# Third pieces on GpSimd, and gathers asked for group by group, in a graph-attention kernel

**Profile.** One profiled execution on the slowest core, in us unless ns is written; L12 is line 12 of the kernel. 1 busy time (PEld: TensorE's weight loads), 2 busy tenths in 40 slices (PEclk: granted clock), 3 DMA queues, 4 the chain that ended last, 5 costly groups with the idle time before them and its releaser, 6 DMA issues.

```text
span 17880.2 us, 481184 instructions
## 1 busy us (share of the span) xinstructions
PE 11544.5 (65%) x137166; PEld 9203.6 (51%) x137167; DVE 13475.3 (75%) x45850; ACT 9077.7 (51%) x30201; POOL 7486.8 (42%) x7093
## 2 busy tenths in 40 slices
PE   5976677767765535555553666777776666777775
PEld 3666666666654533333332665555554665555554
DVE  6777777777771118888888677888888667888888
ACT  0077777777763315555553233555555333555554
POOL 0077777777777763333331001333332001333332
PEclk9978877787776665555555787555555787555555
DMA  1000000000009965555554566444444566444444
GB/s 58 0 3 2 2 2 2 2 2 3 2 22 335 348 201 178 170 172 171 172 170 128 174 231 214 144 143 142 143 144 127 181 229 209 144 143 143 143 144 126
DMA packets 1085910, 2267.06 MB, mean 127 GB/s; under 512 B 280643, under 2 KB 683459, under 8 KB 959940
## 3 DMA queue, kind: packets, MB, share of 16 engines
q1 hardware_dynamic: 811716, 1842.86, 31.0%
q0 software_dynamic: 272384, 404.21, 8.4%
HBM read 1442.36 MB, written 804.09 MB: 126 GB/s over the span
## 4 chain that ended last, share of the span: by engine, by line
PE 26%; issue 25%; DVE 23%; POOL 12%; DMA 6%; DVEq 6%; ACT 1%; SPq 1%; POOLq 0%; ACTq 0%
POOL sorted_records L674 6%; PE bank L1836 6%; POOL arena L686 6%; PE bank L1760 5%; DMA arena<-tail_one_hots 5%; PE bank L1641 3%; PE bank L1802 3%; DVE arena L1433 3%; DVE arena L1427 3%; DVEq L1437 3%; DVE arena L1095 2%; DVE type_sum L1359 2%; DVE arena L1416 1%; DVE arena L1368 1%; PE bank L1779 1%
## 5 line engine op out<-in xcount | busy, mean ns | idle before, releaser
L707 POOL DMA_INDIRECT arena<-tail_rows,idx_c x2880 | 3026.5, 1051 | 8035.4 <-PE bank L1836 4411.5
L674 POOL DMA_INDIRECT sorted_records<-arena x3232 | 3459.4, 1070 | 1858.4 <-issue 958.9
L1836 PE MATMUL bank<-arena 128*128 128x65 bf16 x34560 | 2389.0, 243 | 2306.1 <-DVE arena L1433 2272.3
L1836 PEld LDWEIGHTS bank<-arena 128*128 128x128 bf16 x34560 | 1972.3, 129 | 3265.1 <-issue 1273.2
L831 ACT ACTIVATE arena<-arena,expo 128x65 f32<-128x65 f32 x11520 | 3036.1, 334 | 11.7
L1760 PE MATMUL bank<-arena 128*128 x34560 | 2129.3, 233 | 1225.4 <-DMA arena<-tail_one_hots 498.5
L748 ACT ACTIVATE arena<-arena 128x98 bf16<-128x98 bf16 x9696 | 2775.2, 374 | 0.0
L1760 PEld LDWEIGHTS bank<-arena 128*128 128x128 bf16 x34560 | 2026.8, 114 | 1328.2 <-issue 1298.6
L1368 DVE CUSTOM_DVE_ANT_0 arena<-bank,arena 128x512 bf16<-128x512 f32 x2880 | 1987.1, 690 | 477.7 <-PE bank L1802 323.8
L787 ACT COPY arena<-bank 128x256 f32<-128x256 f32 x2880 | 1078.0, 374 | 2275.2 <-PE bank L1760 2266.9
L1802 PE MATMUL bank<-lg_rows,pick 24*128 24x512 bf16 x2880 | 1715.3, 596 | 590.5 <-issue 579.6
(11 more groups left out here) (271 smaller groups left out, 18416.8 us busy)
## 6 DMA issues: line engine op xcount, KB each, us to landing
tail_rows<-arena SPq DMA_DIRECT2D x360, 1056.0 KB
arena<-tail_one_hots SPq DMA_DIRECT2D x240, 1024.0 KB, 7.2
arena<-head_one_hots SPq DMA_DIRECT2D x240, 1024.0 KB, 5.0
arena<-edge_one_hots SPq DMA_DIRECT2D x960, 256.0 KB, 2.7
arena<-tail_lo_rows SPq DMA_DIRECT2D x120, 1024.0 KB
tail_one_hots<-arena SPq DMA_DIRECT2D x120, 1024.0 KB, 10.4
arena<-head_lo_rows SPq DMA_DIRECT2D x120, 1024.0 KB, 6.6
head_one_hots<-arena SPq DMA_DIRECT2D x120, 1024.0 KB, 8.8
```

What stands on the lines that cost most here:

```text
L674: g.indirect_dma_start(out=rec_d, out_offset=bass.IndirectOffsetOnAxis(ap=dest8[k][:, s:s + 1], axis=0), in_=rec8[k][:, 4 * s:4 * s + 4], ...
L707: g.indirect_dma_start(out=gin[u * CH + k], out_offset=None, in_=rows_d, in_offset=bass.IndirectOffsetOnAxis(ap=idx_c[u % 2][:, k:k + 1], ...
L1836: ins = t.matmul(banks[5 + n % 2][:, 0:W0], edge_oh[n // 2][:, (n % 2 * R + r) * P:(n % 2 * R + r + 1) * P], cut, start=r == 0 and k == 0, ...
```

**Timings so far.**

- median of three runs: 17866.44 us (17863.63 to 17875.97)
- the profiled execution: 17881.92 us, span 17880.2 us
- TensorE matmul, busy: 11544.5 us (65%)
- VectorE, busy: 13475.3 us (75%)
- ScalarE, busy: 9077.7 us (51%)
- GpSimd, busy: 7486.8 us (42%)
- mean granted TensorE clock: 0.654 of full speed

**Reference program.**

```python
def agg(emb):
    a_input = jnp.concatenate([emb[head], emb[tail]], axis=-1)
    h = a_input @ fc_w.T + fc_b
    e = jnp.sum(h * rel_e, axis=-1)
    e = jnp.where(e > 0, e, LEAKY_SLOPE * e)
    m = jax.ops.segment_max(e, head, num_segments=N)
    ex = jnp.exp(e - m[head])
    denom = jax.ops.segment_sum(ex, head, num_segments=N)
    w = ex / denom[head]
    agg_emb = jax.ops.segment_sum(emb[tail] * w[:, None], head, num_segments=N)
    return agg_emb + emb
```

**Patch.** GpSimd makes the third pieces (`third`, moved word for word from VectorE's program). It gathers group n of chunk m+1 in slot n+1 of turn m (the last group in slot 0 of turn m+1), after the sums of group n of chunk m-3 are done; chunk 0 is gathered ahead of the loop. A helper `gathers` counts the gathers of each place of the ring, and the waits on them use it.

```diff
+        def gathers(p, u):
+            return (CHUNKS // RING + (1 if u == 0 else 0)) * p
...
+                def third(m, n):
+                    at_least(pool, g_mm, GB + CH * m + n - 1 if not first(m, 1) or n > 1 else 0)
+                    pool.wait_ge(rest_ready, GB + CH * m + n + 1)
+                    g.tensor_tensor(row_third[n % 2], row_rest[n % 2], upper(row_rest[n % 2]),
+                                    ALU.subtract).then_inc(third_ready, 1)
+
+                def fetch(m, n, u):
+                    if n == 0:
+                        pool.wait_ge(idx_c_ready, (CHUNKS + 1) * p + m + 1)
+                    if not first(m, RING):
+                        pool.wait_ge(g_mm, GB + CH * (m - 4) + n + 1)
+                    pool.sem_inc(lot_begun, 1)
+                    g.indirect_dma_start(
+                        out=gin[u * CH + n], out_offset=None, in_=rows_d,
+                        in_offset=bass.IndirectOffsetOnAxis(ap=idx_c[u % 2][:, n:n + 1], axis=0)).then_inc(gathered[u], 16)
+
                 def one(m, i, u):
                     at = Places(m, i, u)
                     for s in range(CH):
-                        if not at.valid(0):
-                            continue
-                        if s == 0:
-                            pool.wait_ge(idx_c_ready, (CHUNKS + 1) * p + m + 1)
-                            if not first(m, RING):
-                                pool.wait_ge(g_mm, GB + CH * (m - 3))
-                            pool.sem_inc(lot_begun, 1)
-                        for k in (s,) if s < CH - 2 else (CH - 2, CH - 1) if s == CH - 2 else ():
-                            g.indirect_dma_start(
-                                out=gin[u * CH + k], out_offset=None, in_=rows_d,
-                                in_offset=bass.IndirectOffsetOnAxis(ap=idx_c[u % 2][:, k:k + 1], axis=0)).then_inc(gathered[u], 16)
+                        if s and at.valid(0):
+                            fetch(m + 1, s - 1, (u + 1) % RING)
+                        elif s == 0 and not first(m, 1) and not last(m, CHUNKS + 1):
+                            fetch(m, CH - 1, u)
+                        lag, n = (3, s + 1) if s < 7 else (2, 0)
+                        if at.valid(lag):
+                            third(m - lag, n)
+                for n in range(CH):
+                    fetch(0, n, 0)
                 ring_loop(pool, one, 3)
...
# VectorE
-                def third(m, n):
-                    at_least(dve, g_mm, GB + CH * m + n - 1 if not first(m, 1) or n > 1 else 0)
-                    dve.wait_ge(rest_ready, GB + CH * m + n + 1)
-                    v.tensor_tensor(row_third[n % 2], row_rest[n % 2], upper(row_rest[n % 2]),
-                                    ALU.subtract).then_inc(third_ready, 1)
...
                             add(m - lag, n, at.ring(lag), tile)
-                        lag, n = (3, s + 1) if s < 7 else (2, 0)
-                        if at.valid(lag):
-                            third(m - lag, n)
                         go(s)
```

More of the change, by code:

```diff
@@ L1269, in index @@
                         back = (u - 2) % RING
-                        dve.wait_ge(gathered[back], 16 * CH * (RB + (i if u >= 2 else i - 1) + 1))
+                        dve.wait_ge(gathered[back], 16 * CH * (gathers(p, back) + (i if u >= 2 else i - 1) + 1))
                     v.tensor_copy(idx_c[u % 2][:], idx_g[:, bass.ds(m * CH, CH)]).then_inc(idx_c_ready, 1)
@@ L1305, in logits @@
                     b, n = u % 2, 0
-                    dve.wait_ge(gathered[u], 16 * CH * (RB + i + 1))
+                    dve.wait_ge(gathered[u], 16 * CH * (gathers(p, u) + i + 1))
                     if not first(m, 1):
@@ L1508, in head_phase @@
                 dve.wait_ge(added, GB + QG)
+                dve.wait_ge(gathered[0], 16 * CH * gathers(p + 1, 0))
             tail_phase(0)
@@ L1824, in sums @@
                     if n == 0:
-                        pe.wait_ge(gathered[u], 16 * CH * (RB + i + 1))
+                        pe.wait_ge(gathered[u], 16 * CH * (gathers(p, u) + i + 1))
                     if p == 0:
```

**Outcome.** The edit saved 1.1% of the run time.

The changed kernel takes 17663.76 us (median of four runs, 17652.73 to 17680.45), against 17865.03 us of the kernel before in the same comparison: a ratio of 0.9888, with a 95% interval of 0.9871 to 0.9905. That is 201 us less, about a quarter of the 760 us or so that were forecast.

A forecast was written before the change was run, and what follows sets the result against it. VectorE was taken to bound the head phases, with TensorE the next limit and GpSimd a close third; 360 turns times 2.1 us is 760 us, from 17866 to about 17110 us, range 16700 to 17720 us.

The forecast's parts named there:

- about 2.1 us a turn: All three head phases, 360 turns: somewhat over half of VectorE's 3.4 us a turn gained, 760 us in all.
- from busy time to a limit: Head-phase turns: VectorE leads; without the pieces it needs 16.0 us a turn, level with TensorE's 15.9, the next limit.
- the latency: Third piece on GpSimd: starts once the rest is there, past VectorE's addition of 276 ns, so its latency hardly grows.
- the wait named in the trace: Second head phase: TensorE's sums waited 131.7 us of 800, 3.7 us a turn, for the pieces, which puts them on the path.
- GpSimd's piece: Third piece on GpSimd: estimated 0.7 to 0.9 us, about twice VectorE's 424 ns, leaving GpSimd a close third.
- The way to the other side: GpSimd's piece takes 1.6 us or more, a turn 23.5 us, the time about 18330 us; chance of slower 0.19.
- The gathers: GpSimd's gathers move earlier but gain nothing, as no wait of VectorE or TensorE in the rows is for them.

**Why the prediction was wrong.**

**The main cause.** The forecast was about 2.1 us a turn in all 360 turns of the three head phases, some 760 us in all. From the first rest to the last, the first phase gave 222.7 us (1.86 us a turn); the second and third, of 120 turns each, gave 0.1 us each. There two effects of nearly the same size cancel. VectorE's freed time is worth little: with the sums freed from waiting for the piece, letting VectorE go through the 424 ns operation all the same or leaving it out made a difference of 133.6 us over both phases, 0.56 us of the 3.4 us a turn. And a piece that GpSimd makes and the sums wait for cost 237.7 us over the same phases, where waiting for VectorE's piece cost 101.7 us: 136.0 us more.

**The step that failed: from busy time to a limit.** The prediction took VectorE's work as the limit of a turn and TensorE as the next one, so that over half of the 3.4 us taken off VectorE would shorten every turn. But in the second phase VectorE was busy for 698.68 of 800 us, and the 22.2 us turn was never its work end to end. TensorE spreads a group's logits over the partitions, VectorE finds maxima and makes the rest, the piece is made, TensorE sums, and each waits for the other. After the change VectorE was busy for 612.08 us of the 800, and its idle time ahead of the maxima rose from 51.2 to 122.7 us, in waits for TensorE (41.8 to 77.5 us) and for ScalarE's masks (0.4 to 39.7 us). Even with pieces made for only two groups of a phase and the sums waiting for the rest alone, the second and third phase fell only by 1.2 and 0.8 us a turn. The 2.1 us were more than the piece as a whole was worth there.

The Trainium skill, Perfetto Trace Analysis, section "Identifying the Most-Contended Engine", says to take the engine with the highest occupancy as the bottleneck and to optimise it first. Among VectorE, ScalarE and GpSimd, which the page judges by busy share, that was VectorE in both phases, at 87% of the stretch in the second and 86% in the first. The same work taken off it, with the sums not waiting for the piece, gained 238.8 us of 2903.2 in the first phase and 133.6 us of 5244.8 in the second and third together. The measurement decides: the share did not tell the two apart.

**The second step that failed: the latency, and the wait named in the trace.** The prediction held that the piece's latency "hardly grows" on GpSimd, as it need no longer stand behind VectorE's addition of 276 ns. It grew: in the stretch of 11700 to 12500 us a piece was done 0.60 us after its rest before and 0.83 us after it with the change (means), and at 15500 to 16500 us, in the third phase, 0.60 and 0.83 us again. The addition had been no obstacle, as VectorE's piece began 0.11 us after the rest in spite of it; what grew is the operation itself, from 424 to 631 ns. The 131.7 us of 800 that TensorE's sums waited for the piece were taken as a sign that its removal from VectorE shortens the path. After the change the wait was 130.1 us, with GpSimd's name on it; and with nobody making the piece the sums waited 112.0 us for VectorE's addition in its place. So the wait named in the trace was not the price of the piece.

**The first phase: near the forecast.** There a turn was about 24.8 us and VectorE was busy for 859.60 of 1000 us; its work on the piece was worth 2.0 us a turn when varied with the sums freed from it, and the piece waited for cost about the same by either engine (56.5 and 54.3 us). The gain there, 1.86 us a turn, is near the 2.1 that was forecast.

**GpSimd's piece: put too dear by a little.** It was put at 0.7 to 0.9 us and took 631 ns, so GpSimd did not become the limit (458.02 of 800 us busy, 1.6 of the 2.8 us that a group takes). The way to the other side, a piece of 1.6 us or more and a turn of 23.5 us, did not come. Its price of 18330 us was too high in any case: it lengthened all 360 turns from 22.2 us, but the turns of the first phase, at 24.8 us, were longer than 23.5 us already.

**The gathers: half right.** That they gain nothing of themselves held: with the early gathers alone and the piece left on VectorE the kernel took 17876.31 us, 1.0012 of before. That they could be left out of the account did not: with the piece moved and the gathers left at their old place it took 18208.35 us, 1.0199 of before. In the first phase the pieces spaced the gathers out over the turn and VectorE then stood 186.3 us of 1000 waiting for rows to land. The prediction had not asked what an interleaved piece does to the gathers' own landing.

**What stays open.** The trace shows GpSimd's piece to be 0.23 us later than VectorE's, but no run shows how much of the 136.0 us that makes. Worked out from these two numbers, an estimate: 136.0 us over 240 turns are 0.57 us a turn, as much as two or three of a turn's eight pieces would cost if they were on the chain; the sums waited for a piece 3.9 times a turn. One piece a turn also starts 0.85 us after its rest behind a gather, and the sums nearly always wait for it; with the order of piece and gather turned round within each slot the second and third phase were 9.9 us shorter together, but one piece a turn stood behind a gather as before, so that hold-up was not priced. Nor was the handing over between engines. That the two sums of 133.6 and 136.0 us are of the same size is, as far as these runs show, a coincidence.

**What to carry to other kernels.**

Before work is moved off a busy engine, ask whether that engine's idle time is in a loop with the engine it feeds. Where both waited for each other within a turn, as in the second and third phase here, most of the work taken off one of them turned into waiting (a sixth of it was gained), and the latency along the loop counted as much. Measure that latency over a whole stretch before and after, not in a slot or two. The cheap test is to leave out the operation, with the wait for it dropped, and then to put the operation back with nobody waiting; the two differences price the work and the wait apart, stage by stage. And when work is put between the transfers that an engine asks for, look at when the last of them lands, not only at the engine's busy time.

**What the runs showed of the hardware.**

VectorE and GpSimd held each other up in operations on two operands in on-chip memory. With both making the same piece, one of GpSimd's that began 0.03 us ahead of VectorE's took 0.93 us while VectorE's took its usual 0.42; another took its usual 0.62 us, and VectorE's, begun 0.04 us after it, took 0.87 us. The first was the commoner of the two: of 186 such pairs in 800 us, GpSimd's was stretched in 138. The means rose from 631 to 791 ns and from 424 to 552 ns. In the changed kernel the mean rest stayed at 425 ns, though its longest rose from 479 to 819 ns. A small operation of VectorE with two operands there, which fades the maxima (8 elements to a partition), rose from a median of 160 to 271 ns; in the stretch of 11700 to 12500 us a piece of GpSimd's ran beside it all 35 times.

The Trainium skill, SBUF — State Buffer, section "Who interferes with whom", says that a VectorE instruction with two inputs in this memory contends with a GpSimd instruction that reads it, and calls the pair of ports that they share an exclusive lock. The trace of the kernel in which both engines make the piece agrees in the second pair: VectorE's 0.87 us are its own 0.42 and most of the 0.58 us for which GpSimd's piece still ran. In the first pair it was GpSimd's that stretched, by 0.31 us, although it had begun first by the trace.
